# A mixture-of-experts layer: W1 gathered from its f32 rows, with the cast on the way into SBUF

### What is the reference?

```python
x = L0_attn_x                                    # (8, 2048, 1024) f32
x = x + layernorm(attention(layernorm(x)))       # 16 heads of 64, causal, a linear bias per head
x = x + layernorm(ffn(layernorm(x)))

def ffn(x):                                      # 8 experts, two for each token
    z = layernorm(x)
    probs = softmax(z @ rW + rb)                 # 8 columns
    w = top-2 of probs, divided by their sum     # zero elsewhere
    hid = gelu(z @ W1[e] + b1[e])                # W1: 8 x 1024 x 2048 f32
    outs = hid @ W2[e] + b2[e]                   # W2: 8 x 2048 x 1024 f32
    return x + sum over e of w[e] * outs[e]
```

### Which lines change?

W1 is no longer cast ahead of time. Its DRAM copy is gone, and the 32 casts that are left are those of W2. A W1 slot now holds two chunks of 128 input rows with all 2048 columns instead of eight chunks with 512 columns, so that each of eight gathers per block (four before) takes whole f32 rows of W1 and casts them on the way into half a slot. The first product of a block thus needs all four slots at its start, and a slot is free only when the block's whole first product is done. The first block's W1 is loaded with a cast by GpSimd's queue, and a second table of row indices is made.

```diff
-    w1d = nc.dram_tensor("w1d", [NTAB, 4096], BF16, kind="Internal").ap()
+    w1rows = W1.rearrange("e c f -> (e c) f")
...
-            for i in range(8):
-                if i < 4:
-                    e.wait_ge(s_pc[i], 32)
-                src = w1d if i < 4 else w2d
-                e.dma_start(out=ring[i][:, :], in_=chunk_view(src, i % 4)).then_inc(s_first[i], 16)
+            for i in range(4, 8):
+                e.wait_ge(s_pc[i - 4], 16)
+                e.dma_start(out=ring[i][:, :], in_=chunk_view(w2d, i - 4)).then_inc(s_first[i], 16)
...
-        def gather_w(e, b, i, last_row):
+        def gather_w1(e, b, i, last_row):
             slot = ring_of(b, i)
-            j = i % NCH
-            src = w1d if i < NCH else w2d
+            for k in range(2):
+                j = 2 * i + k
+                e.indirect_dma_start(
+                    out=ring[slot][:, k * 2048:(k + 1) * 2048], out_offset=None, in_=w1rows[:, :],
+                    in_offset=bass.IndirectOffsetOnAxis(ap=widx1[:, b * CCH + j:b * CCH + j + 1],
+                                                        axis=0),
+                    bounds_check=last_row, oob_is_err=False).then_inc(s_ring[slot], 16)
+
+        def gather_w2(e, b, i, last_row):
...
-            while n < E * 8:
+            while n < E * 4:
                 precast(e, n)
                 n += 1
+            e.wait_ge(s_ml, 2 * G)
+            for i in range(4):
+                e.dma_start(out=ring[i][:, :].rearrange("p (two f) -> p two f", two=2),
+                            in_=W1[0, i * 256:(i + 1) * 256, :].rearrange(
+                                "(two p) f -> p two f", p=128)).then_inc(s_first[i], 16)
...
                     gather_z(e, b + 2)
+                    e.wait_ge(s_h, FCH * (b + 1))
                     for i in range(4):
-                        e.wait_ge(s_h, FCH * b + 4 * i + 4)
-                        gather_w(e, b + 2, i, last_row)
+                        gather_w1(e, b + 2, i, last_row1)
...
-                    if fc % 4 == 0:
-                        slot = ring_of(b, fc // 4)
-                        if b == 0:
-                            e.wait_ge(s_first[slot], 16)
-                        else:
-                            e.wait_ge(s_ring[slot], 16 * ((b + 1) // 2))
+                    if fc == 0:
+                        for i in range(4):
+                            slot = ring_of(b, i)
+                            if b == 0:
+                                e.wait_ge(s_first[slot], 16)
+                            else:
+                                e.wait_ge(s_ring[slot], 32 * ((b + 1) // 2))
...
-                        o = cc * 512 + (fc % 4) * 128
-                        ins = e.matmul(PB[4 + fc % 2][:, 0:256], ring[slot][:, o:o + 128],
+                        o = (cc % 2) * 2048 + fc * 128
+                        ins = e.matmul(PB[4 + fc % 2][:, 0:256], ring[ring_of(b, cc // 2)][:, o:o + 128],
```

More of the change, by code:

```diff
@@ L26 @@
 RW = 160
-RT_COLS = 120
+RT_COLS = 128
 QW = [128, 128, 256, 256] + [512] * 12
@@ L199, in build_core_program @@
         zidx = es.enter_context(nc.sbuf_tensor("zidx", [128, 2 * NB], I32))
+        widx1 = es.enter_context(nc.sbuf_tensor("widx1", [128, CCH * NB], I32))
         widx = es.enter_context(nc.sbuf_tensor("widx", [128, NCH * NB], I32))
@@ L340, in precast @@
         def precast(e, n):
-            e_, j = n // 8, n % 8
+            e_, j = n // 4, n % 4
             if n >= 4:
                 e.wait_ge(s_pc[n % 4], 16 * (n // 4))
-            if j < 4:
-                dst = chunk_view(w1d, e_ * NCH + j).rearrange("p (cc f) -> p cc f", cc=CCH)
-                src = W1[e_, :, j * 512:(j + 1) * 512].rearrange("(cc p) f -> p cc f", p=128)
-            else:
-                dst = chunk_view(w2d, e_ * NCH + j - 4).rearrange("p (fc h) -> p fc h", fc=4)
-                src = W2[e_, (j - 4) * 512:(j - 3) * 512, :].rearrange("(fc p) h -> p fc h", p=128)
+            dst = chunk_view(w2d, n).rearrange("p (fc h) -> p fc h", fc=4)
+            src = W2[e_, j * 512:(j + 1) * 512, :].rearrange("(fc p) h -> p fc h", p=128)
             e.dma_start(out=dst, in_=src).then_inc(s_pc[n % 4], 16)
@@ L365, in gather_z @@
                 in_offset=bass.IndirectOffsetOnAxis(ap=bidx[:, b:b + 1], axis=0)).then_inc(s_b1[b % 2], 16)
-        def gather_w(e, b, i, last_row):
+        def gather_w1(e, b, i, last_row):
             slot = ring_of(b, i)
-            j = i % NCH
-            src = w1d if i < NCH else w2d
+            for k in range(2):
[7 more added lines that the diff above has]
+            slot = ring_of(b, i)
+            j = i - NCH
             e.indirect_dma_start(
-                out=ring[slot][:, :], out_offset=None, in_=src[:, :],
+                out=ring[slot][:, :], out_offset=None, in_=w2d[:, :],
                 in_offset=bass.IndirectOffsetOnAxis(ap=widx[:, b * NCH + j:b * NCH + j + 1],
@@ L386, in pool_program @@
         def pool_program(e):
-            bound = e.alloc_register("last_row")
-            e.reg_mov(bound, NTAB - 1)
-            last_row = e.snap(bound)
+            bound1 = e.alloc_register("last_row1")
+            e.reg_mov(bound1, E * C - 1)
+            last_row1 = e.snap(bound1)
+            bound2 = e.alloc_register("last_row2")
+            e.reg_mov(bound2, NTAB - 1)
+            last_row2 = e.snap(bound2)
             e.dma_start(out=rW_s[:, :].rearrange("p (cc e) -> p cc e", cc=CCH),
@@ L421, in pool_program @@
             for i in range(4):
-                e.wait_ge(s_pc[i], 16 * (E * 2))
+                e.wait_ge(s_pc[i], 16 * E)
             e.wait_ge(s_tab, 1)
@@ L428, in pool_program @@
             for i in range(4):
-                gather_w(e, 1, i, last_row)
+                gather_w1(e, 1, i, last_row1)
             gather_z(e, 1)
             for i in range(4, 8):
-                gather_w(e, 1, i, last_row)
+                gather_w2(e, 1, i, last_row2)
             e.wait_ge(s_accst[0], 16 * (TC // 2))
@@ L449, in pool_program @@
                             e.wait_ge(s_o, 2 * b + 2)
-                        gather_w(e, b + 2, i, last_row)
+                        gather_w2(e, b + 2, i, last_row2)
             scatter_o(e, NB - 1, 1)
@@ L839, in tables @@
             e.drain()
-            e.tensor_scalar(v3, v3, float(NCH * 128), None, ALU.mult)
+            v4 = tb[:, 664:664 + NB]
             e.tensor_scalar(same, same, float(FAR), None, ALU.mult)
             e.drain()
-            e.tensor_add(v3, v3, same)
+            e.scalar_tensor_tensor(v4, v3, float(C), same, ALU.mult, ALU.add)
+            e.scalar_tensor_tensor(v3, v3, float(NCH * 128), same, ALU.mult, ALU.add)
             e.drain()
+            e.tensor_tensor(widx1[:, :].rearrange("p (b j) -> p b j", j=CCH), bc(tb, 664, 664 + NB, CCH),
+                            bc_mid(rtab_s, 120, 120 + CCH, NB), ALU.add)
             e.tensor_tensor(widx[:, :].rearrange("p (b j) -> p b j", j=NCH), bc(tb, 616, 616 + NB, NCH),
@@ L1167, in _host_consts @@
     rtab[:, 118] = p
+    for j8 in range(8):
+        rtab[:, 120 + j8] = j8 * 128 + p
     idtab = (np.arange(17, dtype=np.int32)[None, :] * 128 + np.arange(128, dtype=np.int32)[:, None])
```

### What does the profiler show before the change?

One profiled execution on the slowest core, in us unless ns is written; L12 is line 12 of the kernel. 1 busy time (PEld: TensorE's weight loads), 2 busy tenths in 40 slices (PEclk: granted clock), 3 DMA queues, 4 the chain that ended last, 5 costly groups with the idle time before them and its releaser, 6 DMA issues.

```text
span 2200.7 us, 28451 instructions; the slowest of 8 cores (2120.7 to 2200.7 us)
## 1 busy us (share of the span) xinstructions
PE 1684.7 (77%) x8177; PEld 751.3 (34%) x8177; DVE 884.3 (40%) x2108; ACT 744.9 (34%) x1587; POOL 405.7 (18%) x401
## 2 busy tenths in 40 slices
PE   1399588889889889898764442899989999888960
PEld 0244233322111111111122111565665566555630
DVE  4533663243554646546445556121212211111118
ACT  0000026666656556565411111222222222121214
POOL 1000010000000000000001113444445444434210
PEclk9999775555555555555566555899999999989985
DMA  9619849999999980000263324664837356226186
GB/s 176 128 20 115 96 65 111 110 111 110 108 110 109 110 94 1 1 1 1 70 226 116 126 102 158 183 194 119 293 59 211 108 134 211 41 47 206 26 231 266
DMA packets 115939, 258.74 MB, mean 118 GB/s; under 512 B 22984, under 2 KB 64440, under 8 KB 106576
## 3 DMA queue, kind: packets, MB, share of 16 engines
q0 software_dynamic: 97504, 187.81, 50.0%
q1 hardware_dynamic: 18288, 69.10, 9.2%
HBM read 391.18 MB, written 125.70 MB: 235 GB/s over the span
## 4 chain that ended last, share of the span: by engine, by line
PE 73%; DVE 9%; issue 5%; DVEq 4%; DMA 3%; ACT 3%; another core or an unknown queue 1%; ACTq 1%; SPq 0%; POOL 0%; POOLq 0%
PE ps L642 16%; PE ps L548 14%; PE ps L661 14%; PE ps L533 13%; PE ps L484 5%; PE ps L607 4%; PE ps L500 3%; DMA xpp<-x 2%; DVE recf_s L927 2%; ACT slabs L705 2%; PE ps L515 1%; PE ps L620 1%; DVE x1t L986 1%; ACT hid L757 1%
## 5 line engine op out<-in xcount | busy, mean ns | idle before, releaser
L705 ACT ACTIVATE slabs<-ps,alibi_s 128x512 bf16<-128x512 f32 (+2 forms) x896 | 451.8, 553 | 488.5 <-PE ps L533 487.3
L642 PE MATMUL ps<-zT,ring 128*128 128x256 bf16 x2944 | 350.2, 280 | 62.9 <-ACT hid L757 46.2
L548 PE MATMUL ps<-slabs,vgD 128*65 128x512 bf16 (+2 forms) x836 | 335.2, 496 | 53.9 <-DVE slabs L959 53.7
L533 PE MATMUL ps<-qT,kT 64*128 64x512 bf16 (+2 forms) x896 | 329.8, 455 | 47.8 <-ACT slabs L705 40.6
L757 ACT ACTIVATE hid<-ps,b1g 128x256 bf16<-128x256 f32 x368 | 173.0, 474 | 559.2 <-PE ps L642 514.1
L661 PE MATMUL ps<-ring,hid 128*128 128x512 bf16 x1472 | 321.4, 379 | 2.4 <-ACT hid L757 0.9
L642 PEld LDWEIGHTS ps<-zT,ring 128*128 128x128 bf16 x2944 | 274.9, 99 | 139.3 <-issue 77.1
L959 DVE TENSOR_TENSOR slabs<-slabs,masks_s 128x512 bf16<-128x512 bf16 (+2 forms) x256 | 95.4, 383 | 323.6 <-ACT slabs L705 319.9
L927 DVE RECIPROCAL recf_s<-ps 1x512 f32<-1x512 f32 (+2 forms) x96 | 219.1, 2283 | 8.2 <-PE ps L548 5.8
L1071 DVE TENSOR_SCALAR zT<-ps,lgb_s 128x256 bf16<-128x256 bf16 x184 | 60.7, 401 | 392.3 <-PE ps L620 392.3
L533 PEld LDWEIGHTS ps<-qT,kT 64*128 64x128 bf16 x896 | 79.9, 100 | 368.2 <-issue 359.0
(11 more groups left out here) (157 smaller groups left out, 1079.2 us busy)
## 6 DMA issues: line engine op xcount, KB each, us to landing
w1d<-W POOLq DMA_DIRECT2D x32, 1024.0 KB, 38.3
w2d<-W POOLq DMA_DIRECT2D x32, 1024.0 KB, 38.3
xpp<-x SPq DMA_DIRECT2D x8, 1024.0 KB, 12.8
x0t<-x SPq DMA_DIRECT2D x16, 512.0 KB, 5.0
x1d<-x1t SPq DMA_DIRECT2D x16, 512.0 KB
accd<-accst SPq DMA_DIRECT2D x16, 512.0 KB, 3.0
x1T<-x1d SPq DMA_DIRECT2D x4, 2048.0 KB, 20.5
accT<-accd SPq DMA_DIRECT2D x8, 1024.0 KB, 12.9
```

Of the source, the lines that this page charges most:

```text
L533: e.matmul(PB[hp][:, 0:qw], lw, qT[r0:r0 + 64, pi * T + qs:pi * T + qs + qw], start=True, stop=True, tile_position=tile).then_inc(s_sc, 1)
L548: e.matmul(PB[2 + 2 * gpar + hp][0:mtop, 0:qw], stat, slabs[:, slot * 512:slot * 512 + qw], start=(k == 0), stop=(k == K - 1)).then_inc(s_ ...
L642: ins = e.matmul(PB[4 + fc % 2][:, 0:256], ring[slot][:, o:o + 128], zT[b % 2][:, cc * 256:(cc + 1) * 256], start=(cc == 0), stop=(cc == C ...
L705: e.activation(slabs[:, slot * 512:slot * 512 + qw], PB[hp][:, 0:qw], AF.Exp, bias=alibi_s[:, ac:ac + 1], scale=0.125).then_inc(s_ex, 1)
```

### How long did it take before?

| what | before |
|---|---|
| median of 3 runs | 2231.0 us (2204.64 to 2277.13) |
| profiled execution, its own time | 2202.25 us |
| its span, slowest of 8 cores | 2200.7 us (the cores: 2120.7 to 2200.7) |
| TensorE matmuls busy | 1684.7 us, 77% of the span |
| GpSimd's DMA queue | 187.81 MB, 50.0% of 16 engines' span |
| DRAM casts of W1, of W2 | 32 and 32 pieces of 1024 KB, 38.3 us to landing |
| weight gathers | 88 for W1 and 88 for W2, about 1.0 us of GpSimd each |

### Did it help?

The kernel now needs 5.2% more time.

The changed kernel takes 2336.8 us (median of 4 runs, 2326.03 to 2349.7), the kernel before 2254.07 us (4 runs, 2204.64 to 2293.98). The ratio is 1.052, with a 95% interval of 1.0325 to 1.0715: slower. It leaves out disturbed runs, which the medians hold, and so it is not the quotient of the two.

The account below looks back on a forecast made before the run. The prediction took TensorE to bound the expert stage. It summed 0 us from fewer casts, 8 us of expert-change stalls and 4 us for the second block's tokens to about 12 us over 2231, giving 2243 us, range 2190 to 2305.

Parts of the forecast that it names:

- Four more gathers per block cost GpSimd about 5 us, off the path.: Expert stage: the added gathers occupy GpSimd about 5 us per block, counted as nothing in the forecast sum.
- the 46.2 us that the first product waited for GELU: Expert stage before the change: part of the first product's 62.9 us idle time, cited when calling TensorE the bound.
- The 51 us between the dies: End of the kernel before: the dies already end 51 us apart, which was taken to widen the range.
- A weight load is already hidden: Expert stage: neither matmul line lists a wait for a weight transfer, so nothing is gained there.
- the cast fits: Expert stage: W1 with cast plus W2 needs 26 + 12 = 38 us, plus scatters, within 46 us; fits singly.
- The rival in which the cast runs at only 111 GB/s: Expert-stage loads take 38 us; some eight at about 9 us each end it at 2305 us; any slower outcome 0.25.
- 0 us: Attention: removing 32 of 64 casts through DRAM gains 0 us, since they are off the path that sets the end.
- The 8 us of stalls where experts change: Expert stage: both slot sets changing expert in neighbouring blocks stalls 5 to 10 us, entered as 8.
- the 4 us for the second block's tokens: After routing: the first load may hold the second block's tokens for up to 5 us, entered as 4.
- 12 were forecast: Whole kernel: the sum 0 + 8 + 4, about 12 us slower than the median of 2231 us.
- The range: Whole kernel: 2190 to 2305 us, with chances 0.12 faster, 0.63 within 2%, 0.25 slower.

### Why was the prediction wrong?

**The cause of the loss.** The die whose cores end last lost 135 us (2173.6 to 2308.9 us), the other 28. W1's f32 rows are fetched by eight gathers per block instead of four. Each occupies GpSimd for about 1.0 us and comes 1.3 us after the one before, so the four W2 gathers behind them are issued later: before, on the four cores of that die, they began 1.9 to 2.5 us ahead of the next first product and ended 2.4 to 2.9 us into it (medians over blocks); in the changed kernel they began 0.2 to 2.1 us into it and ended 5.4 to 7.6 us into it. On one die of the chip TensorE's signals become late while GpSimd issues such a row, and in a first product each group of eight matmuls waits for the GELU of two groups earlier, so that the lateness turns into idle time. Within a second product nothing waits for a GELU, and the lateness costs less there: the changed kernel's second products idle 1.3 us on core 0 and 15.7 us on core 3, the first products 127 and 138 us. Four numbers show the cause. Cutting the W1 gathers of the kernel before in two, with bf16 weights, gave a ratio of 1.047 where the change gave 1.052. Issuing the W2 gathers about 3 us later in the kernel before, with nothing else changed, gave 1.031; issuing them behind the sixth group of the first product gave 1.034, and the lateness moved there with them. Halving the W1 gathers of the changed kernel brought the late GELUs (those that start over 1.5 us after their matmuls ended) from 147 to 266 us of lateness per core back to 28 to 101, where they were 24 to 107 before the change. How much of the loss is the longer row itself and how much its place was not separated.

**"Four more gathers per block cost GpSimd about 5 us, off the path."** This is the step that failed. The 5 us were right, and GpSimd is idle most of the time; but their place in time was on the path: the die with late signals lost 107 us more than the other, where the prediction had nothing. The row of before that told of it was the 46.2 us that the first product waited for GELU, on a core where GELU itself takes 0.47 us per group. The prediction read it as a fixed cost of the stage and did not ask what GELU had waited for (37.3 us on no event in the profile), nor why the other die had 0.3 us of the same wait. The 51 us between the dies were counted as spread, though they were the mechanism that the change then fed.

**"A weight load is already hidden", and the cast fits.** Right. The cast gathers ran at 155 and 163 GB/s in two stretches where 161 was taken from Wk's load, and W1 stalled TensorE by 7.2 us in two waits on core 4, whose die has no late signals. The rival in which the cast runs at only 111 GB/s did not come; its time of 2305 us was too low all the same.

**"0 us" from half the casts being gone.** Right. On core 4 attention took 769.7 us before and 769.9 us after, from the start of its first exponential to that of its last. It ran at the same pace once the casts had ended: TensorE was busy 453 of 520 us (87%) in the changed kernel, by stretches on core 3, against 423 of 485 with casts before.

```profile
500.00:1020.00 520.00, 453.38 (x1061) 89.63 (x1062) 278.96 (x335) 326.24 (x555) 0.00 (x0) 0.50 0.03 4
```

**The 8 us of stalls where experts change, and the 4 us for the second block's tokens,** were the right mechanism, too small. On core 4 waits for tokens cost 14.1 us, 9.0 of them for the second block's, and W1 itself 7.2 us, 21 us where 12 were forecast. Two things were not foreseen: the matmuls took 6.2 us longer, and the expert stage started 7.5 us later, in all 35 of the 36.2 us by which this core ends later. Of the 7.5 us, 2.6 stood already at the start of attention, and 4.0 are a wait for residual rows, of which one took 32.7 us to land (24.5 us at the most before). The first block's W1 is loaded with its cast at that time; that this is the reason was not tried.

**The range**, 2190 to 2305 us, was built on queues and transfers. The die without late signals, which has these alone, lost 28 us at its median and 36 on core 4; the range held nothing for signals that come late.

The Trainium skill's page "DMA: Bandwidth & Descriptors" says, in "SWDGE vs HWDGE vs iDMA", that a DMA issued from GpSimd has its descriptors computed by software on that engine. The trace fits that: a gather holds GpSimd for about 1.0 us whether its rows are moved or skipped, in halves or whole.

### What carries over to other kernels?

Count a gather by when it is issued as well as by its bytes: four more of them per block moved the next ones further into a stretch where every group waits for a signal. Where a fast handshake between two engines shows waits that end on nothing in the profile, compare the dies core by core first, and find what else is issued at that moment; then move that in time and see whether the waits move with it. Fewer gathers, each taking two rows for one index, took the large loss away without giving up the cast; the kernel was still 1.6% slower than the one before.

### What did the runs show of the hardware that was not expected?

- While GpSimd issued a row of gathers, TensorE's signals reached ScalarE and VectorE late on the four cores of one die, mostly by 2 to 7 us and by up to 19 us on cores 2 and 3 of the changed kernel; on the other die no GELU was over 1.5 us late in any of the seven traces, though its gathers were issued in the same way (with the W2 gathers behind the sixth group, from 6.2 to 11.0 us into the first product on both). It was die 0 in four of them and die 1 in three.
- Rows that are skipped for their index are not free of packets: packets under 512 B fell from 22,984 to 8,648 when nothing was skipped. They did not cause the lateness: it was 87 to 121 us per core without them.
- The lateness does not depend on what a gather moves: with the W2 gathers behind the sixth group, it was 8.5 to 9.8 us in blocks in which no weight gather moved a row and 8.6 to 9.7 us in those that moved most.
- Only one direction is late: on core 0 of the changed kernel the matmuls that wait for a GELU started within 0.15 us of the last thing that they waited for.
- Open: which part of the chip holds the signals back, why on one die, and whether the writing of descriptors, the packets of skipped and moved rows alike, or the signals of the transfers do it. No run here tells these apart.
